# Decoder layer on one core: a separate order for the last 512 steps, and x1 plus a bias row in a buffer of its own

**Profile.** One profiled execution on the slowest core, in us unless ns is written; L12 is line 12 of the kernel. 1 busy time (PEld: TensorE's weight loads), 2 busy tenths in 40 slices (PEclk: granted clock), 3 DMA queues, 4 the chain that ended last, 5 costly groups with the idle time before them and its releaser, 6 DMA issues.

```text
span 1510.3 us, 51059 instructions
## 1 busy us (share of the span) xinstructions
PE 1435.8 (95%) x22484; PEld 947.6 (63%) x22484; DVE 1014.2 (67%) x2098; ACT 744.4 (49%) x1434; POOL 569.5 (38%) x688
## 2 busy tenths in 40 slices
PE   8989999999999999999999999999999999997765
PEld 6756566666757666676766666675665667565433
DVE  1667767767676777767677776767677676767440
ACT  2425554645555563655556364455645445563321
POOL 3325352533535252453426144342524434242401
PEclk9999999999999999999999999999999999999987
DMA  8201100101100010111001010111001011100101
GB/s 275 89 3 32 34 18 16 50 16 33 32 34 17 16 49 17 33 33 33 17 22 44 16 50 16 34 32 34 18 16 49 17 33 32 33 4 16 33 15 45
DMA packets 40270, 53.02 MB, mean 35 GB/s; under 512 B 9442, under 2 KB 30194, under 8 KB 40050
## 3 DMA queue, kind: packets, MB, share of 16 engines
q1 hardware_dynamic: 40050, 49.76, 10.2%
HBM read 37.16 MB, written 12.59 MB: 33 GB/s over the span
## 4 chain that ended last, share of the span: by engine, by line
PE 89%; issue 6%; DVE 2%; POOL 2%; ACT 1%; POOLq 1%; DMA 0%; SPq 0%; DVEq 0%; ACTq 0%
PE bank L1051 41%; PE bank L1069 7%; PE bank L1276 7%; PE bank L1079 6%; PE bank L1263 4%; PE bank L1163 3%; PE bank L1122 3%; PE bank L1231 2%; PE bank L1143 2%; PE bank L1172 2%; PE bank L1059 2%; PE bank L1244 2%; PE bank L1149 1%; PE bank L1222 1%; PE bank L1157 1%
## 5 line engine op out<-in xcount | busy, mean ns | idle before, releaser
L543 POOL TENSOR_TENSOR b<-ut,eye 128x256 f32<-128x256 f32 x192 | 136.8, 731 | 361.3 <-DVE ut L896 341.7
L701 ACT ACTIVATE az<-bank 128x320 f32<-128x320 f32 x192 | 66.7, 399 | 200.5 <-PE bank L1069 200.0
L1051 PE MATMUL bank<-xnT_c,w1e 128*128 128x512 f32 x256 | 129.5, 632 | 8.8 <-DMA row_e<-w2o_row 8.8
L952 DVE RECIPROCAL oT_x<-bank 128x256 f32<-128x256 f32 x64 | 107.7, 1724 | 35.2 <-PE bank L1276 35.2
L649 ACT ACTIVATE p<-bank,nm 128x512 f32<-128x512 f32 x128 | 87.0, 688 | 83.2 <-DVE nm L841 83.0
L1051 PE MATMUL bank<-xnT_a,wqkv 128*128 128x512 f32 x256 | 125.5, 614 | 0.0
L1051 PE MATMUL bank<-w2e,hT 128*128 128x256 f32 x512 | 118.8, 385 | 2.7 <-ACT hT L756 2.7
L719 ACT ACTIVATE pT<-bank 128x512 f32<-128x512 f32 x128 | 69.5, 604 | 104.8 <-PE bank L1265 104.7
L952 DVE RECIPROCAL oT<-bank 128x256 f32<-128x256 f32 x64 | 112.4, 1756 | 6.8 <-PE bank L1276 4.3
L926 DVE TENSOR_REDUCE m<-bank 128x8 f32<-128x512 f32 x128 | 82.2, 684 | 46.4 <-PE bank L1231 46.4
L447 POOL TENSOR_SCALAR var_eps_c<-mv_c 128x4 f32<-128x4 f32 x16 | 3.7, 234 | 283.0 <-DVE mv_c L777 283.0
(11 more groups left out here) (209 smaller groups left out, 3173.3 us busy)
## 6 DMA issues: line engine op xcount, KB each, us to landing
x_in<-in_x SPq DMA_DIRECT2D x16, 512.0 KB, 4.0
w1e<-in_W SPq DMA_DIRECT2D x16, 512.0 KB, 3.2
w2e<-w2o SPq DMA_DIRECT2D x16, 512.0 KB, 4.4
out<-base SPq DMA_DIRECT2D x16, 512.0 KB, 3.4
row_e<-w2o_row SPq DMA_DIRECT2D x16, 128.0 KB, 4.7
hT<-in_W2T SPq DMA_DIRECT2D x2, 512.0 KB, 4.9
w2o<-hT SPq DMA_DIRECT2D x2, 512.0 KB
pT_x<-in_ctxT SPq DMA_DIRECT2D x1, 1024.0 KB
```

Source lines behind the costliest of these rows:

```text
L543: return g.tensor_tensor(b7[:, q, :], ut[:, q, :], eye[28 if it else 7][:].unsqueeze(1) .broadcast_to([P, 4, LM]), ALU.subtract).then_inc( ...
L952: return v.reciprocal(oT[x][:, k, half], tile(i, ("den" + x, k))[:, half]).then_inc(dve_done, 1)
L1051: last = mm(dst, lhsT, rhs, start=(k == 0), stop=(k == len(pairs) - 1))
```

**Old kernel.**

- median of 3 runs: 1508.6 us (1506.45 to 1513.19)
- the profiled execution's own time: 1512.32 us
- its span: 1510.3 us
- TensorE busy: 1435.8 us (95%)
- VectorE busy: 1014.2 us (67%)
- ScalarE busy: 744.4 us (49%)
- GpSimd busy: 569.5 us (38%)
- mean granted clock of TensorE: 0.983 of full speed

**Computes.**

```python
def _moore_penrose_pinv(x, num_iters):
    I = jnp.eye(m, dtype=x.dtype)
    V = x
    for _ in range(num_iters):
        KV = x @ V
        V = 0.25 * V @ (13.0 * I - KV @ (15.0 * I - KV @ (7.0 * I - KV)))
    return V
...
attn1 = jax.nn.softmax(sim1, axis=-1)
attn2 = jax.nn.softmax(sim2, axis=-1)
attn3 = jax.nn.softmax(sim3, axis=-1)
attn2_inv = _moore_penrose_pinv(attn2, PINV_ITERS)
out = attn1 @ (attn2_inv @ (attn3 @ v))
...
x = x + _L0_attn_ref(_layernorm(x, axis=-1), ...)
x = x + _L0_xattn_ref(_layernorm(x, axis=-1), ctx_1024, ctx_1024, mask, ...)
x = x + _L0_ffn_ref(_layernorm(x, axis=-1), ...)
```

**Change tried.** TURN is written anew: the same steps in a somewhat different order, with lags of 0 to 4 turns where they were 2 to 12, so that the steps that are done once (loads of constants, fusing of expert weights) are spread over fewer turns at the start. The new list LAST holds 512 steps of items 12 to 15, with the item behind the @. `program()` leaves them out of the turns and puts them behind everything else, in the order of that list. The banks are handed out by the same rule along the new order. The steps of items 14 and 15 are mixed in LAST in another proportion than in the turns: for example the cross attention of item 13 (`tx`, `ox`, `wx`) stands behind the whole inverse of item 14, and the feed-forward of item 13 (`h`) behind item 15's `w1`.

`x1b` writes x1 plus the bias row into a new buffer, x1_box, so it no longer waits for `lnB`, and `wx` reads from there. It waits for the item before to have read x1_box, and `w1` waits for GpSimd's two readers of x1.

```diff
 TURN = """
-    S.fc A.az.4.0-11 D.lmq.0-10 A.az.4.1-11 A.e1.1.2-11 P.den1.0-11 D.wb.4.0-11 D.wb.4.1-11 D.lmq.1-10
-    A.e1.1.1-11 G.ksq-10 G.qbd-10 P.jT.4-11 P.jZ.4-11 P.f.4-10 S.exp-12 S.w2.6-6 D.rec1.0.0-11
-    D.ut.4.0-11 P.s2-10 D.ut.4.1-11 G.b7.5.1-11 D.uz.4.0-11 D.uz.4.1-11 P.den1.1-11 D.rec1.1.0-11
...
+    S.fc P.s2-2 P.iZ.5-3 P.iT.5-3 G.cst-2 A.az.5.0-3 G.row-4 D.rec1.1.0-3 A.f.4-2 D.wb.5.1-3 A.az.5.1-3
+    D.wb.5.0-3 P.h.2-4 G.kbd-2 D.s2-2 P.jZ.5-3 A.f.2-1 D.uz.5.1-3 D.uz.5.0-3 D.rec1.1.1-3 P.h.1-4 P.y-3
+    P.s3.0-2 A.h.2-4 D.y-3 P.o1.0-3 P.o1.1-3 D.rec1.0.1-3 D.o1.0-3 D.o1.1-3 D.mx3.0.0-2 D.mx3.0.2-2
+    A.e2-2 P.h.3-4 A.e3.0.0-2 D.mx3.0.3-2 D.mx3.0.1-2 P.w1.1-3 A.e3.0.2-2 D.soft2-2 D.w1.1-3 A.e3.0.3-2
...
+
+
+LAST = """
+    A.az.0.1@14 D.y3.0@12 A.xnTa.1@15 P.jT.0@14 D.mx1.1.0@14 S.out@12 P.jZ.0@14 D.ut.0.0@14 P.xnTa.0@15
+    D.ut.0.1@14 G.b7.1.0@14 D.uz.0.0@14 P.mTx@13 A.xnTa.0@15 D.uz.0.1@14 G.b7.1.1@14 A.mTx@13
+    D.mx1.1.1@14 P.iZ.1@14 D.mx1.1.2@14 P.iT.1@14 A.az.1.0@14 D.mx1.1.3@14 A.az.1.1@14 P.k.0@15
+    D.wb.1.0@14 D.wb.1.1@14 D.mp1@14 P.jT.1@14 A.k.0@15 P.jZ.1@14 D.ut.1.0@14 D.ut.1.1@14 P.mT1@14
+    G.b7.2.0@14 D.uz.1.0@14 P.k.1@15 A.mT1@14 D.uz.1.1@14 G.b7.2.1@14 D.lmk.0@15 P.iZ.2@14 A.k.1@15
+    P.iT.2@14 A.az.2.0@14 D.lmk.1@15 A.az.2.1@14 P.t1.0@14 D.wb.2.0@14 G.ksq@15 D.wb.2.1@14 P.t1.1@14
+    A.e1.0.0@14 A.e1.0.1@14 A.e1.0.2@14 P.jT.2@14 G.kbd@15 A.e1.0.3@14 P.q.0@15 D.ut.2.0@14 D.ut.2.1@14
+    A.e1.1.0@14 G.b7.3.0@14 A.e1.1.1@14 G.b7.3.1@14 A.e1.1.2@14 P.jZ.2@14 A.q.0@15 P.q.1@15 D.uz.2.0@14
...
+    D.y@15 A.ex.1.1@14 A.ex.1.2@14 P.o1.0@15 D.recx.0.0@14 A.ex.1.3@14 P.o1.1@15 P.denx.1@14 D.o1.0@15
+    G.row@13 D.o1.1@15 P.ox.0@14 D.recx.1.0@14 P.w1.0@15 D.recx.0.1@14 P.w1.1@15 D.w1.0@15 D.recx.1.1@14
+    P.ox.1@14 P.h.0@13 D.w1.1@15 D.ox.0@14 P.h.1@13 D.lnB@15 A.h.0@13 P.h.2@13 A.h.1@13 D.ox.1@14
+    G.lnB@15 P.wx.0@14 A.h.2@13 P.wx.1@14 D.wx.0@14 P.h.3@13 D.wx.1@14 D.lnC@14 P.vx@15 A.h.3@13
...
+    A.ex.1.3@15 P.denx.1@15 D.recx.0.1@15 P.ox.1@15 P.h.0@14 G.row@14 D.recx.1.0@15 P.h.1@14 D.ox.0@15
+    A.h.0@14 D.recx.1.1@15 P.h.2@14 A.h.1@14 D.ox.1@15 P.wx.0@15 A.h.2@14 P.wx.1@15 D.wx.0@15 P.h.3@14
+    D.wx.1@15 D.lnC@15 A.h.3@14 P.y3.0@14 G.rsC@15 A.nmC@15 P.y3.1@14 D.y3.0@14 P.xnTc.0@15 D.y3.1@14
+    P.xnTc.1@15 A.xnTc.0@15 S.out@14 A.xnTc.1@15 P.gate@15 A.gate@15 P.logit@15 D.logit@15 S.exp@15
+    G.base@15 P.h.0@15 G.row@15 P.h.1@15 A.h.0@15 P.h.2@15 A.h.1@15 P.h.3@15 A.h.2@15 A.h.3@15 P.y3.0@15
+    P.y3.1@15 D.y3.0@15 D.y3.1@15 S.out@15
 """
 
 
@@ -72,6 +133,7 @@
 
 
 TURN_STEPS = [parse(w) for w in TURN.split()]
+LAST_STEPS = [(parse(w)[0], int(i), parse(w)[1]) for w, i in (word.split("@") for word in LAST.split())]
 DEPTH = max(back for _, _, back in TURN_STEPS)
 
 
@@ -116,13 +178,14 @@
 
 def program():
 
-    steps = []
+    steps, last = [], set(LAST_STEPS)
     for turn in range(BATCH + DEPTH):
         for engine, step, back in TURN_STEPS:
             i = turn - back
             if 0 <= i < BATCH and not (i and once(step)):
-                steps.append((engine, i, step))
-    return steps
+                if (engine, i, step) not in last:
+                    steps.append((engine, i, step))
+    return steps + LAST_STEPS
 
 
 PROGRAM = program()
@@ -251,6 +314,7 @@
         az = sb("az", [P, 2, 4, LM + DH])
         y_bd = sb("y_bd", [P, PAIRS, 32])
         x1 = sb("x1", [P, T, D])
+        x1_box = sb("x1_box", [P, T, D])
         ctxT = sb("ctxT", [P, KD, LM])
         kxT = sb("kxT", [P, KD, B * LM])
         kx_bd = sb("kx_bd", [P, KD, 2, LM])
@@ -552,10 +616,10 @@
                 if kind == "x1b":
                     if c := unmet(pool, "D", i, ("lnB",)):
                         pool.wait_ge(dve_done, c)
-                    if c := unmet(pool, "G", i, ("lnB",)):
-                        pool.wait_ge(pool_done, c)
+                    if c := unmet(pool, "D", i - 1, ("wx", 0), ("wx", 1)):
+                        pool.wait_ge(dve_done, c)
                     all_consts(pool)
-                    return add_row(x1[:], x1[:], box_row).then_inc(pool_done, 1)
+                    return add_row(x1_box[:], x1[:], box_row).then_inc(pool_done, 1)
                 if kind == "kxbd":
                     if c := unmet(pool, "D", 0, ("kx", i // 8)):
                         pool.wait_ge(dve_done, c)
@@ -958,12 +1022,12 @@
                         dve.wait_ge(dve_done, c)
                     return v.tensor_tensor(oT[x][:, n, :], tile(i, step)[:], oT[x][:, n, :], ALU.mult).then_inc(dve_done, 1)
                 if kind in ("w1", "wx"):
-                    dst, res = (x1, xr) if kind == "w1" else (x2, x1)
+                    dst, res = (x1, xr) if kind == "w1" else (x2, x1_box)
                     if kind == "w1":
                         if c := unmet(dve, "G", i, ("xr",)):
                             dve.wait_ge(pool_done, c)
-                        if c := unmet(dve, "D", i - 1, ("wx", 0), ("wx", 1)):
-                            dve.wait_ge(dve_done, c)
+                        if c := unmet(dve, "G", i - 1, ("lnB",), ("x1b",)):
+                            dve.wait_ge(pool_done, c)
                     else:
                         if c := unmet(dve, "G", i, ("x1b",)):
                             dve.wait_ge(pool_done, c)
```

More of the change, by code:

```diff
@@ L29 @@
 TURN = """
-    S.fc A.az.4.0-11 D.lmq.0-10 A.az.4.1-11 A.e1.1.2-11 P.den1.0-11 D.wb.4.0-11 D.wb.4.1-11 D.lmq.1-10
-    A.e1.1.1-11 G.ksq-10 G.qbd-10 P.jT.4-11 P.jZ.4-11 P.f.4-10 S.exp-12 S.w2.6-6 D.rec1.0.0-11
-    D.ut.4.0-11 P.s2-10 D.ut.4.1-11 G.b7.5.1-11 D.uz.4.0-11 D.uz.4.1-11 P.den1.1-11 D.rec1.1.0-11
-    P.iZ.5-11 A.az.5.1-11 A.f.4-10 A.az.5.0-11 G.b7.5.0-11 P.iT.5-11 P.h.2-12 S.w2.3-4 D.wb.5.1-11
-    D.wb.5.0-11 S.f.2-10 D.s2-10 P.jZ.5-11 G.base-12 D.uz.5.1-11 P.h.1-12 D.uz.5.0-11 A.h.2-12
@@ new lines @@
+    D.wb.5.0-3 P.h.2-4 G.kbd-2 D.s2-2 P.jZ.5-3 A.f.2-1 D.uz.5.1-3 D.uz.5.0-3 D.rec1.1.1-3 P.h.1-4 P.y-3
+    P.s3.0-2 A.h.2-4 D.y-3 P.o1.0-3 P.o1.1-3 D.rec1.0.1-3 D.o1.0-3 D.o1.1-3 D.mx3.0.0-2 D.mx3.0.2-2
+    A.e2-2 P.h.3-4 A.e3.0.0-2 D.mx3.0.3-2 D.mx3.0.1-2 P.w1.1-3 A.e3.0.2-2 D.soft2-2 D.w1.1-3 A.e3.0.3-2
+    A.e3.0.1-2 P.w1.0-3 D.w1.0-3 P.f.1-1 P.f.7-2 D.lnB-3 G.xr-2 A.h.1-4 A.f.7-2 S.x-1 G.lnB-3 P.h.0-4
+    P.p3T.0-2 P.p3T.3-2 P.p3T.2-2 P.p3T.1-2 A.h.0-4 A.p3T.0-2 A.p3T.1-2 P.x2T-2 S.f.5-3 P.s3.1-2 A.x2T-2
@@ new lines @@
+    A.p3T.2-2 A.h.3-4 D.mx3.1.3-2 D.mx3.1.1-2 A.p3T.3-2 P.a.0-2 A.e3.1.3-2 A.e3.1.1-2 P.a.1-2 P.zT.0-2
+    D.mx3.1.2-2 D.mx3.1.0-2 P.kx.0-2 P.y3.1-4 A.a.0-2 P.p3T.7-2 P.p3T.5-2 A.e3.1.2-2 A.e3.1.0-2 S.f.1-2
+    G.b7.0.0-2 P.p3T.6-2 A.zT.0-2 P.p3T.4-2 P.xnTb.0-3 A.a.1-2 D.lnA-1 G.b7.0.1-2 A.p3T.7-2 S.w2.6-1
+    P.xnTb.1-3 D.kx.0-2 A.p3T.5-2 P.f.5-2 A.p3T.6-2 G.x1b-3 A.p3T.4-2 P.fb A.xnTb.0-3 P.s1.0-2
+    A.xnTb.1-3 A.f.5-2 D.y3.1-4 P.zT.1-2 P.iT.0-2 A.zT.1-2 D.mx1.0.0-2 S.w2.3-1 P.qx.0-3 G.lnA-1 P.z-2
@@ new lines @@
+    P.f.0-1 S.cn-1 D.mx1.0.2-2 P.f.3-1 D.wb.0.1-2 A.qx.0-3 D.mx1.0.3-2 P.qx.1-3 A.qx.1-3 D.z-2 P.kx.1-2
+    D.mx1.0.1-2 D.wb.0.0-2 P.sx.0-3 D.mxx.0.1-3 D.kx.1-2 P.sx.1-3 D.nmA-1 D.mxx.0.3-3 D.mxx.0.0-3
+    P.y3.0-4 D.mxx.1.2-3 S.w2.5-1 D.mxx.1.3-3 D.mxx.1.1-3 P.iZ.0-2 A.az.0.0-2 D.mxx.1.0-3 D.mxx.0.2-3
+    A.f.1-1 P.xnTa.1-1 A.az.0.1-2 A.xnTa.1-1 A.f.0-1 D.mpx-3 S.f.6-3 P.xnTa.0-1 D.y3.0-4 A.xnTa.0-1
+    P.jZ.0-2 P.jT.0-2 D.uz.0.0-2 P.f.6-1 D.uz.0.1-2 P.s1.1-2 P.mTx-3 D.fb D.ut.0.0-2 D.ut.0.1-2
@@ new lines @@
+    G.b7.1.0-2 G.b7.1.1-2 D.mx1.1.3-2 P.k.0-1 D.mx1.1.1-2 P.iZ.1-2 A.mTx-3 P.iT.1-2 D.mx1.1.0-2
+    D.mx1.1.2-2 A.k.0-1 P.tx.0-3 A.az.1.0-2 A.az.1.1-2 D.wb.1.0-2 D.wb.1.1-2 P.jT.1-2 D.mp1-2 P.jZ.1-2
+    A.ex.0.1-3 D.ut.1.1-2 D.ut.1.0-2 A.ex.0.0-3 S.f.7-3 A.ex.0.2-3 A.ex.0.3-3 P.tx.1-3 A.f.6-1
+    A.ex.1.0-3 A.ex.1.2-3 A.ex.1.1-3 A.ex.1.3-3 P.denx.0-3 P.k.1-1 D.uz.1.0-2 P.mT1-2 A.mT1-2 G.b7.2.1-2
+    P.denx.1-3 P.ox.1-3 P.ox.0-3 P.vx-2 D.uz.1.1-2 D.recx.0.0-3 A.k.1-1 D.recx.0.1-3 G.b7.2.0-2
@@ new lines @@
+    D.recx.1.0-3 D.ox.0-3 D.recx.1.1-3 P.iZ.2-2 P.iT.2-2 P.q.0-1 D.ox.1-3 S.fb-3 D.wb.2.1-2 D.lmk.0-1
+    A.az.2.1-2 A.az.2.0-2 D.wb.2.0-2 P.wx.1-3 D.vx-2 S.w2.2 P.wx.0-3 D.wx.1-3 P.t1.0-2 A.f.3-1 S.out-4
+    D.wx.0-3 S.w2.4-1 D.lnC-3 P.v.0-1 A.e1.0.1-2 A.e1.0.3-2 G.rsC-3 A.q.0-1 P.jT.2-2 D.ut.2.1-2
+    D.ut.2.0-2 G.b7.3.0-2 P.jZ.2-2 D.uz.2.1-2 D.uz.2.0-2 P.v.1-1 G.b7.3.1-2 P.iZ.3-2 P.iT.3-2 A.nmC-3
+    D.v.0-1 P.xnTc.1-3 A.az.3.0-2 S.w2.7-1 P.xnTc.0-3 D.lmk.1-1 A.az.3.1-2 D.v.1-1 A.xnTc.1-3 A.xnTc.0-3
@@ new lines @@
+    D.wb.3.0-2 D.wb.3.1-2 P.jZ.3-2 A.e1.0.2-2 G.ksq-1 G.base-3 A.e1.0.0-2 S.ctx-1 P.gate-3 S.f.2-2
+    D.uz.3.0-2 S.w2.1 A.gate-3 P.jT.3-2 G.kxbd-2 D.ut.3.0-2 P.t1.1-2 S.f.0-1 P.logit-3 P.q.1-1 P.f.2
+    P.f.4-1 A.e1.1.1-2 D.logit-3 D.ut.3.1-2 D.uz.3.1-2 A.q.1-1 G.b7.4.0-2 G.b7.4.1-2 P.iZ.4-2 P.iT.4-2
+    D.lmq.0-1 A.az.4.1-2 P.den1.0-2 D.lmq.1-1 A.e1.1.0-2 S.w2.0 A.az.4.0-2 S.f.3-2 D.wb.4.1-2 A.e1.1.3-2
+    D.wb.4.0-2 P.jZ.4-2 D.rec1.0.0-2 P.jT.4-2 D.ut.4.1-2 S.exp-3 A.e1.1.2-2 P.den1.1-2 S.f.4-2
@@ new lines @@
```

(51 more changed lines are left out.)

**Predicted.** The prediction took TensorE to bound most of the span and the last items' chains to set the time at the end. From 1508.6 us, minus 17 idle and minus 3 clock gave 1488.6, say 1489 us, range 1472 to 1502.

**After the run.** The edit saved 1.6% of the run time.

The changed kernel takes 1485.49 us (median of 4 runs, 1483.33 to 1486.89). The kernel before, run beside it, has a median of 1510.89 us over 4 runs (1506.45 to 1518.35). The ratio is 0.984, with a 95% interval of 0.9805 to 0.9873: the change makes the kernel faster by about 25 us, 1.6%.

The account below looks back on a forecast made before the run.

Parts of the forecast that it names:

- a new turn can win almost nothing: Over most of the span TensorE is busy for 99.34 us of 100, so reordering the turn gains almost nothing there.
- The strongest way to the other side: Full stretch: reordered turn makes TensorE wait, 97.5 us of 100, costing about 24 us, 1513 us; slower by over 0.5%: 0.07.
- How much of the idle time is filled: TensorE from 1350 us on: 13.9 us idle after 1480 us stay; half of the other 33.6 filled, about 17 us.
- Where the rest would come back: Item 15's six inverse steps: the idle time not filled returns as stalls, as their products take turns with other engines.
- The clock: At the end, fuller slices lift TensorE's clock, 0.91, 0.73 and 0.78 in the last three; worth 3 us.
- The copy of x1: The x1 copy only frees GpSimd's order, off the path; worth 0 to 1 us at the end.
- The sum: Whole kernel: 1508.6 - 17 for idle time - 3 for the clock = 1488.6 us, say 1489.

**Why the prediction was right in its time, and wrong about the copy and the inverse.**

**The main cause.** The gain comes from the separate order of the last 512 steps, and this order needs the separate buffer, because in it `w1` of one item stands in front of the `wx` of the item before. Without the order, with all the rest of the change, the kernel took 1512.38 us beside 1505.77 us for the kernel before. With the order and the buffer, but with the old turn, it took 1483.38 us beside the same 1505.77 us. In the traces of before and after, item 14's inverse begins at 1277.4 and 1275.4 us, and the end behind that step shrinks from 232.9 to 208.7 us. Its TensorE idle time falls from 48.2 to 25.5 us, and its busy time from 184.7 to 183.2 us. The order defers cross attention and feed-forward of items 13 and 14. Item 15's inverse begins 37.1 us sooner and takes 11.8 us longer, since it now shares TensorE with that deferred work and meets a lower clock, so item 15's self-attention ends 25.3 us sooner. From there to the end both kernels need about 91 us. That the end hangs on this chain is shown by a run that only placed item 15's `w1` and layer norm behind item 14's `wx`: its statistics began 8.4 us later, and the time rose by 10.1 us (0.9% by the ratios to the kernel before), the span of the trace by 10.7 us.

**That a new turn can win almost nothing** was right. The full stretch was at 99.34 us of 100 before and is at 99.19 after. The strongest way to the other side was that the new turn makes TensorE wait there. From 400 to 1100 us the changed kernel's TensorE is idle for 8.5 us and the one before for 5.9 us, so there is a little of it, and nothing like the 24 us that were feared. The run without the separate order is 0.5% slower than the kernel before. What costs those 0.5% was not separated.

**How much of the idle time is filled.** The prediction left 13.9 us at the very end untouched and expected half of the other 33.6 us, about 17 us, to be filled. The 13.9 us stayed, as expected: behind the first product of item 15's gate TensorE is idle for 13.9 us before and 13.2 us after, since gate, choice of expert and its weights follow each other with no other item left. From the start of item 14's inverse to the end 22.8 us of idle time are gone, 22.1 of them in front of the gate, so this term was too small by 5 us.

**Where the rest would come back.** The prediction expected new stalls in item 15's six inverse steps. This step was wrong. The idle time from the first of them to item 15's `w1` fell from 12.6 to 6.2 us. What made the stretch longer is 18.2 us more of TensorE's busy time in it, of which a part is a slower clock. From 1371 to 1391 us the clock stood at 0.50, that is at 1.2 GHz, with TensorE busy for 17.7 of 20 us:

```profile
1371.00:1391.00 20.00, 17.68 (x246) 9.61 (x250) 7.05 (x21) 8.34 (x13) 4.47 (x5) 0.50 0.18 61
```

Eight matmuls `qxT,kx_bd` took 2.09 us there and 1.14 us at the full clock in the same trace. By that ratio the 17.7 us would be 9.6 us at full clock, so the slow clock makes about 8 of the 18.2 us; this is an estimate. Three traces with the same work between the two steps agree with it: the run with the separate order behind the old turn, the run with item 15's `w1` placed later, and the changed kernel, in this order. Their busy time rises by 2.5 us while the clock falls by 0.05:

```profile
1326.72:1390.32 63.60, 57.31 (x1082) 33.98 (x1078) 47.19 (x96) 28.79 (x52) 25.69 (x28) 0.89 0.07 22
1327.12:1391.92 64.80, 58.49 (x1083) 34.42 (x1079) 47.34 (x96) 28.81 (x52) 25.70 (x28) 0.87 0.07 21
1327.06:1393.07 66.01, 59.82 (x1083) 35.38 (x1079) 47.12 (x96) 28.79 (x52) 25.67 (x28) 0.84 0.07 21
```

In the 8 us in front of the slow stretch TensorE had four short waits, 3.1 us together, the longest of 1.55 us, for the gate's activation. The length of one wait does not decide it: the kernel before had a wait of 3.14 us in its stretch, and its clock was 1.00 there.

```profile
1384.97 3.69 PE L1051 MATMUL bank<-wo,oT_x 128*128 128x256 f32 x16 [3.14 <-DVE oT_x L959]
```

The Trainium skill, page "TensorE: Matmul & The Clock Gate", section "What's actually happening", says that a gate passes only some of the pulses of a 2.4 GHz clock, depending on how busy the engine has been recently. The trace shows the two levels, 1.00 and 0.50, and the short waits ahead of the fall; what tipped it is not shown.

**The clock.** The prediction took 3 us for a higher clock. From the start of item 14's inverse to the end TensorE's busy time fell by 1.5 us for the same work. The clock rose behind item 15's self-attention, from 0.79 to 0.94, and fell in its inverse, from 1.00 to 0.84. The direction was right and the size half of what was said.

**The copy of x1.** The prediction said that it only frees GpSimd's order, off the path, and is worth 0 to 1 us. This was wrong, and it was the step that misread the code. With the sum written in place, VectorE's `w1` of one item may not write x1 before `wx` of the item before has read it. In the new order `w1` of item 15 stands in front of `wx` of item 14, and `w1` of item 14 in front of `wx` of item 13. The copy is what allows that; `x1b` itself still waits for VectorE's statistics of x1, and only no longer for GpSimd's normalisation. With the copy kept, but item 15's `w1` and layer norm placed behind item 14's `wx`, where x1 in place would force them, the time rose by 10.1 us to 1495.56 us. With x1 in place and the order repaired for both items the kernel took 1517.70 us, 32 us more than the changed kernel and 0.8% more than the one before. TensorE waited 20.6 us in two waits for normalised x1. A part of that lies in how the order was repaired, so what the copy is worth against the best order without it stays open. The predicted total was not hurt, because the order that was forecast already took this freedom for granted.

**The sum.** Minus 17 for idle time and minus 3 for the clock gave 1488.6 us from 1508.6. The traces give minus 22.8 and minus 1.5 from the start of item 14's inverse on and minus 2 in front of it, 26.2 us between the two spans. The 2 us go with the separate order too: item 14's inverse begins at 1277.4 and 1277.9 us in the two traces without it, and at 1274.9 to 1275.5 us in the four with it. The measured 1485.49 us lies 3.5 us under the prediction, and the gain is 25 us instead of 20, since the prediction filled too little.

The Trainium skill, page "Perfetto Trace Analysis", section "Optimization Strategies", names as the goal to keep the matmul engine as busy as possible. The traces of this case agree: TensorE was busy for 95.1% of the span before, 96.1% after, and 94.6% with x1 in place, in spans of 1510.3, 1484.1 and 1514.8 us. Between these three kernels it is the order of the last items' steps that changes how much idle time there is.

**What to carry to other kernels.**

Where a software pipeline over items is full in the middle, look for the time at its end: the order of the middle kept older items' work in front of the last item's chain here, and then nothing was left to fill that chain's gaps. Give the last items an order of their own that starts the last item's chain early and keeps the older items' work as filler. Before pricing a buffer that is copied instead of updated in place, ask which later writer it sets free to pass which earlier reader; its worth may lie in orders that are otherwise impossible, and not in the instruction that writes it.

**What was not expected of the hardware.**

Up to the start of item 14's inverse, with the same work, TensorE is busy for 1243.3 to 1244.3 us in the four traces with the new turn and for 1251.1 and 1251.4 us in the two with the old one. The length is nearly the same, 1274.9 to 1277.9 us, so the new turn has more idle time and less busy time. The granted clock of the whole stretch is 1.00 with the new turn and 0.99 with the old one. That can be only a part of it, because from 400 to 1100 us it is 1.00 in both, the kernel before first and then the changed one:

```profile
400.00:1100.00 700.00, 694.14 (x11251) 459.00 (x11244) 506.91 (x1047) 372.13 (x713) 280.73 (x320) 1.00 0.09 29
400.00:1100.00 700.00, 691.46 (x11206) 459.08 (x11199) 505.44 (x1047) 371.25 (x712) 281.73 (x320) 1.00 0.09 29
```

What makes up for the additional idle time was not tried.
